# First mixture of experts: 71 tiles in one straight phase, six row buffers, a semaphore of its own for each linear layer's weights

## The chip, the cores and the metric

The program runs on one core of a Trainium2 chip. The metric is the device time of one execution in microseconds (us), from the first to the last instruction with what the launch adds around them. Three executions of the kernel before took 3117.57, 3125.11 and 3132.90 us, so the median is 3125.11 us.

## The reference, cut to what matters

The program is a two-layer language-model tower over 4 x 1024 tokens of width 256. Each layer is attention and then a mixture of experts. Only the first layer's mixture is changed in its code (the second loses its last, empty tile):

```python
def _L0_ffn_ref(x, Wg, bg, W1, b1, W2, b2):      # 8 experts, top 2, hidden width 1024
    gate_scores = jax.nn.softmax(x @ Wg + bg, axis=-1)
    topk_scores, topk_idx = jax.lax.top_k(gate_scores, TOP_K)
    topk_scores = topk_scores / (jnp.sum(topk_scores, axis=-1, keepdims=True) + 1e-08)
    onehot = jax.nn.one_hot(topk_idx, NUM_EXPERTS, dtype=x.dtype)
    combine_w = jnp.einsum('bsk,bske->bse', topk_scores, onehot)
    output = jnp.zeros_like(x)
    for e in range(NUM_EXPERTS):
        h = jax.nn.gelu(x @ W1[e] + b1[e])       # W1[e]: 256 x 1024
        y = h @ W2[e] + b2[e]                    # W2[e]: 1024 x 256
        output = output + y * combine_w[..., e:e + 1]
    return output
```

## The kernel before, in words

**Stages.** The program runs start, projections, attention and mixture for layer 0, and the last three again for layer 1. A stage is one or more phases. A phase (L60) takes its semaphores, lets each engine run its own list of instructions, and ends by waiting for all engines; then GpSimd (POOL) clears the semaphores (L71, L72) and a second barrier follows (L74). On POOL the end of a phase contains a DRAIN (recorded on L64).

**Mixture.** `route` (L1121) computes the gate, sorts the normed rows by expert into `x_rows` in DRAM with scatters issued by POOL, and writes `tile_table`: for each tile of 128 rows its expert (row 0), its first row (row 1), and whether its weights must be loaded (row 2; 0 where the tile two before, which used the same weight slot, had the same expert). Sorted by expert, at most 4096 x 2 / 128 + 7 = 71 tiles are needed (`tiles`, L107); for the second mixture 63. `combine` (L1699) then reads `y_rows` and adds the two choices of each token.

**`experts` (L1384) before the change.** A first phase holds one POOL iota (L1410), the row numbers for rows that have no target. Then a loop on all engines (`nc.Fori`, L1418) makes 3 passes; each pass is a phase of 24 tiles written out straight, 72 tiles in all (L108 to L110). For tile i of a pass:
- SP reads the tile's first row from the table and loads 128 rows into one of NX = 4 buffers (L1435), once the tile four before is done with it.
- PE runs `up(i)`, `turn(i + 1)`, `down(i)` in this order (L1479 to L1485). `turn` (L1447) transposes the rows; `up` (L1459) makes the 8 x 128 hidden values, 16 matmuls that are recorded as 32; `down` (L1472) makes the output, 8 matmuls recorded as 16. `up` first waits for the tile's weights (L1452).
- ScalarE (ACT) issues the weight loads and applies gelu (L1513). At the head of tile i it calls `load_w(i + 1)` (L1489): two values are read from the table, then it waits until `down(i - 1)` is done (L1495), then issues W1 (L1497) and W2 (L1500). Both count on one semaphore of the slot, and `up` waits for 32, that is for both. There are two slots. Where the table says that no load is needed, the DMA is issued with a false condition and moves nothing.
- VectorE (DVE) copies the transposed rows out of PSUM (L1525), computes the target rows (L1529) and adds the second bias to the output (L1548).
- POOL scatters the output rows to `y_rows` by an indirect DMA (L1558), and at the end of the pass waits for all of them (L1560).

The weight loads, the order that this study turns on:

```python
if i >= NW:
    act.wait_ge(y_full, i - NW + 1)                                             # L1495
act.dma_start(w1[:, i % NW], src1, cond=need).then_inc(w_in[i % NW], 16)        # L1497
act.dma_start(w2[:, i % NW], src2, cond=need).then_inc(w_in[i % NW], 16)        # L1500
...
pe.wait_ge(w_in[i % NW], (16 if layer else 32) * (i // NW + 1))                 # L1452, in up(i)
```

**`experts_narrow` (L1563)** serves the second mixture: one phase, no loop, 64 tiles, 12 row buffers. `experts` is called for layer 0 alone, so its branches for `layer` 1 are not used.

Of the kernel before, what the change touches and what calls it, by code (L numbers as in the profile page):

```python
# [23 lines left out]
P = 128  # L24
B, S, D = 4, 1024, 256
TILES = B * S // P
DT = D // P
# [71 lines left out]
class Expert:  # L99


    def __init__(self, experts, top, hidden, per, slots):
        self.E, self.top, self.F = experts, top, hidden
        self.FT = max(1, hidden // P)
        self.FP = min(P, hidden)
        self.cap = B * S + P
        self.tiles = B * S * top // P + experts - 1  # L107
        self.per, self.slots = per, slots  # L108
        self.passes = -(-self.tiles // self.per)
        self.NT = self.passes * self.per  # L110
        self.zero_row = experts * self.cap
        self.rows = self.zero_row + P
# [4 lines left out]
MOE0, MOE1 = Expert(8, 2, 1024, 24, 2), Expert(32, 1, 64, 32, 4)  # L117
# [1266 lines left out]
def experts(nc, t, a, layer, m, x):  # L1384

    E, FT, FP, F, NW = m.E, m.FT, m.FP, m.F, m.slots
    with ExitStack() as own:
        sb, ps = buffers(nc, own, f"experts{layer}")
        w1 = sb("w1", [P, NW, DT, F])
        w2 = None if layer else sb("w2", [FP, NW, FT, D])  # L1390
        b1 = x.b1
        KR = FP + 32 if layer else FP
        NX = 4 if layer == 0 else 8
        HB = 512 // P
        HBANKS = -(-FT // HB)
        xr = sb("x_tile", [P, NX, XW])
        target = sb("target_row", [P, NX], I32)
        spare = sb("spare_row", [P, m.per])
        xT = sb("xT_tile", [P, 2, DT, P])
        hT = sb("hidden", [KR, 2, FT, P])  # L1400
        y = sb("y_tile", [P, NX, D])
        psX = ps("x", [P, 2, 512])
        psH = ps("hidden", [FP, 2, 1024])
        psY = ps("y", [P, 2, 512])
        W1, _, W2, _ = (a[n] for n in EXPERT_NAMES[layer])
        with phase(nc) as (block,):

            @block.gpsimd
            def _(pool):
                pool.iota(spare[:], pattern=[[P, m.per]], base=m.top * B * S, channel_multiplier=1,  # L1410
                          allow_small_or_imprecise_dtypes=True)

            if layer:
                @block.vector
                def _(dve):
                    dve.memset(hT[FP:KR], 1.0)

        with nc.Fori(0, m.passes) as it:  # L1418
            names = ([f"w_in{i}" for i in range(NW)] + [f"x_in{i}" for i in range(NX)] +
                     [f"y_out{i}" for i in range(NX)] +  # L1420
                     ["turned", "xT_ready", "hidden_full", "hidden_ready", "y_full", "y_ready",
                      "target_ready"])
            with phase(nc, *names) as (block, *sems):
                w_in, x_in, y_out = sems[0:NW], sems[NW:NW + NX], sems[NW + NX:NW + 2 * NX]
                (turned, xT_ready, hidden_full, hidden_ready, y_full, y_ready,
                 target_ready) = sems[NW + 2 * NX:]

                @block.sync
                def _(sp):
                    def load_x(i):  # L1430
                        row = sp.value_load(t.table[0:1, 1, bass.ds(it * m.per + i, 1)], min_val=0, max_val=m.rows - P)
                        if i >= NX:
                            sp.wait_ge(turned, i - NX + 1)
                            sp.wait_ge(target_ready, i - NX + 1)
                        sp.dma_start(xr[:, i % NX, :], t.x_rows[layer][bass.ds(row, P), :]).then_inc(x_in[i % NX], 16)  # L1435

                    for i in range(m.per):
                        load_x(i)

                @block.tensor  # L1440
                def _(pe):
                    def turn(i):
                        pe.wait_ge(x_in[i % NX], 16 * (i // NX + 1))
                        if i >= 2:
                            pe.wait_ge(xT_ready, i - 1)
                        for dt in range(DT):
                            mm = pe.transpose(psX[:, i % 2, dt * P:(dt + 1) * P], xr[:, i % NX, dt * P:(dt + 1) * P],  # L1447
                                              t.ident[:])
                        mm.then_inc(turned, 1)

                    def up(i):
                        pe.wait_ge(w_in[i % NW], (16 if layer else 32) * (i // NW + 1))  # L1452
                        pe.wait_ge(xT_ready, i + 1)
                        for ft in range(FT):
                            if i >= 2 and ft % HB == 0:

                                pe.wait_ge(hidden_ready, FT * (i - 2) + min(ft + HB, FT))
                            for dt in range(DT):
                                mm = pe.matmul(psH[:, i % 2, ft * P:ft * P + P], w1[:, i % NW, dt, ft * P:ft * P + FP],  # L1459
                                               xT[:, i % 2, dt, :], start=(dt == 0), stop=(dt == DT - 1))  # L1460
                            if ft % HB == HB - 1 or ft == FT - 1:
                                mm.then_inc(hidden_full, 1)

                    def down(i):
                        if layer:
                            e = pe.value_load(t.table[0:1, 0, bass.ds(it * m.per + i, 1)], min_val=0, max_val=E - 1)
                        if i >= 2:
                            pe.wait_ge(y_ready, i - 1)
                        for ft in range(FT):
                            pe.wait_ge(hidden_ready, FT * i + ft + 1)  # L1470
                            w = x.w2[:, bass.ds(e, 1), :].rearrange("p o d -> p (o d)") if layer else w2[:, i % NW, ft, :]
                            mm = pe.matmul(psY[:, i % 2, 0:D], hT[:, i % 2, ft, :], w,  # L1472
                                           start=(ft == 0), stop=(ft == FT - 1))
                        mm.then_inc(y_full, 1)

                    ahead = layer
                    for i in range(1 + ahead):
                        turn(i)
                    for i in range(m.per + ahead):  # L1479
                        if i < m.per:  # L1480
                            up(i)
                        if i + 1 + ahead < m.per:
                            turn(i + 1 + ahead)
                        if i >= ahead:
                            down(i - ahead)  # L1485

                @block.scalar
                def _(act):
                    def load_w(i):  # L1489
                        if i >= m.per:  # L1490
                            return
                        e = act.value_load(t.table[0:1, 0, bass.ds(it * m.per + i, 1)], min_val=0, max_val=E - 1)
                        need = act.value_load(t.table[0:1, 2, bass.ds(it * m.per + i, 1)], min_val=0, max_val=1)
                        if i >= NW:
                            act.wait_ge(y_full, i - NW + 1)  # L1495
# [6 lines left out]
                    for i in range(NW - 1):  # L1502
                        load_w(i)
                    for i in range(m.per):
                        if not layer:
                            load_w(i + NW - 1)
# [320 lines left out]
```

## Time and profile before

| | |
|---|---|
| median of three executions | 3125.11 us (3117.57 to 3132.90) |
| profiled execution, its own time | 3131.19 us |
| its span, first to last instruction | 3129.5 us, 49429 instructions |
| mean granted TensorE clock | 0.876 of full speed |
| busy: PE, PEld | 2517.5 us (80%), 1608.3 us (51%) |
| busy: DVE, ACT, POOL | 1592.7 us (51%), 1287.3 us (41%), 482.1 us (15%) |
| first mixture's tiles | from 1082 to 1670 us of the span |

PE is the matrix engine, PEld its weight loads, SP the engine that issues most DMAs; a q behind an engine's name is its sequencer, which issues DMAs and branches. The busy shares are means over stages with different limits, so the first mixture has to be read by itself. The timeline lists instructions by their start on the span's clock; the figure in brackets is the engine's idle time before and what ended it. The wait view sums such idle times. All stages are separated by barriers, so a microsecond saved inside the mixture's phase moves everything behind it by as much.

### The profile page before, as it was taken

How to read it: one execution, taken by the hardware profiler on the slowest of the kernel's cores; microseconds unless marked ns; L12 is line 12 of the kernel's file. 1: busy time of each engine (PE TensorE's matmuls, PEld its weight loads, DVE VectorE, ACT ScalarE, POOL GpSimd, SP SyncE). 2: the span in 40 equal slices, each digit the busy share in tenths (PEclk: the TensorE clock that was granted, in tenths of full speed). 3: DMA queues.
4: the chain of work that ended last, by engine and by line, in shares of the span. 5: the costliest groups of instructions: out<-in, count | busy, mean ns of one | idle time of the engine just before them, and what ended most of it. 6: DMA issues, size and time to landing. Idle time of an engine off the chain costs nothing. (4 is left out here: it accounts for less than half of the span.)

```text
span 3129.5 us, 49429 instructions
## 1 busy us (share of the span) xinstructions
PE 2517.5 (80%) x17595; PEld 1608.3 (51%) x17597; DVE 1592.7 (51%) x2953; ACT 1287.3 (41%) x2751; POOL 482.1 (15%) x552
## 2 busy tenths in 40 slices
PE   4674999999965099898992959999999999983285
PEld 2341444444435098797992615555555555543253
DVE  4586666666624111111115567766776776715533
ACT  0341655555532032222221515655655665650032
POOL 7341000000002511111110000000000000001443
PEclk6785999999985599999996969999999999995577
DMA  4246433333201413322223573223223223005345
GB/s 113 82 138 138 71 63 63 64 65 63 42 9 48 141 59 101 113 90 84 89 86 115 182 155 56 37 38 65 37 40 63 38 42 62 17 12 119 95 152 186
DMA packets 216522, 252.79 MB, mean 81 GB/s; under 512 B 38412, under 2 KB 166748, under 8 KB 216149
## 3 DMA queue, kind: packets, MB, share of 16 engines
q1 hardware_dynamic: 175414, 171.57, 24.9%
q0 software_dynamic: 19872, 44.49, 4.4%
q10 hardware_dynamic: 20992, 33.56, 3.1%
q8 instruction: 144, 2.36, 0.3%
q14 instruction: 100, 0.82, 0.1%
HBM read 278.48 MB, written 88.00 MB: 117 GB/s over the span
## 5 line engine op out<-in xcount | busy, mean ns | idle before, releaser
L1047 ACT ACTIVATE attn_prob<-attn_ps_scores_and_out 128x512 f32<-128x512 f32 (+3 forms) x1792 | 883.2, 554 | 716.9 <-PE attn_ps_scores_and_out L970 318.2
L779 DVE CUSTOM_DVE_ANT_0 attn_junk<-attn_ps_aux,all_bias_strip 128x1024 bf16<-128x1024 f32 x512 | 617.2, 1224 | 218.5 <-PE attn_ps_aux L757 213.6
L757 PE MATMUL attn_ps_aux<-attn_k_rows,attn_q_rows 96*128 96x512 bf16 (+3 forms) x1792 | 529.9, 377 | 108.0 <-DMA attn_k_rows<-qk_parts 69.4
L960 PE MATMUL attn_ps_scores_and_out<-attn_q_rows,attn_k_rows 122*128 122x512 bf16 (+4 forms) x1792 | 584.0, 365 | 13.9 <-ACT attn_prob L1047 8.3
L773 DVE TENSOR_REDUCE attn_mx<-attn_ps_aux 128x1 f32<-128x640 f32 (+6 forms) x352 | 355.1, 1026 | 136.8 <-PE attn_ps_aux L760 132.6
L970 PE MATMUL attn_ps_scores_and_out<-all_band,all_ident_r 128*128 128x192 f32 (+2 forms) x1280 | 340.5, 360 | 0.0
L757 PEld LDWEIGHTS attn_ps_aux<-attn_k_rows,attn_q_rows 96*128 96x128 bf16 x1792 | 133.5, 100 | 396.1 <-issue 123.3
L1513 ACT ACTIVATE experts_hidden<-experts_ps_hidden,kept_b 128x128 f32<-128x128 f32 x576 | 164.4, 369 | 359.5 <-PE experts_ps_hidden L1459 359.4
L1459 PE MATMUL experts_ps_hidden<-experts_xT_tile,experts_w 128*128 128x128 f32 x2304 | 276.1, 279 | 24.6 <-DMA experts_w<-L_ffn_W 23.4
L1459 PEld LDWEIGHTS experts_ps_hidden<-experts_xT_tile,experts_w 128*128 128x128 f32 x2304 | 273.3, 195 | 33.0 <-DMA experts_w<-L_ffn_W 29.1
L970 PEld LDWEIGHTS attn_ps_scores_and_out<-all_band,all_ident_r 128*128 128x128 f32 x1280 | 245.0, 193 | 72.1 <-issue 0.8
L996 PE MATMUL attn_ps_scores_and_out<-attn_prob,attn_v 128*32 128x256 f32 x4096 | 274.9, 386 | 0.7 <-ACT attn_prob L1047 0.7
L1472 PE MATMUL experts_ps_y<-experts_w,experts_hidden 128*128 128x256 f32 x1152 | 260.8, 379 | 0.0
L960 PEld LDWEIGHTS attn_ps_scores_and_out<-attn_q_rows,attn_k_rows 122*128 122x128 bf16 (+1 forms) x1792 | 166.2, 99 | 171.7 <-ACT attn_prob L1047 55.9
L1472 PEld LDWEIGHTS experts_ps_y<-experts_w,experts_hidden 128*128 128x128 f32 x1152 | 213.3, 190 | 26.2
L793 POOL DMA_DIRECT2D attn_sums_folded<-attn_oT x32 | 23.0, 720 | 1300.7 <-ACT attn_oT L1037 1300.7
L1525 DVE COPY experts_xT_tile<-experts_ps_x 128x256 f32<-128x256 f32 x72 | 30.6, 425 | 332.0 <-PE experts_ps_x L1447 332.0
L987 PE MATMUL attn_ps_scores_and_out<-attn_prob,attn_v 128*32 128x512 f32 (+3 forms) x1536 | 168.5, 511 | 2.7 <-ACT attn_oT L1037 0.4
L996 PEld LDWEIGHTS attn_ps_scores_and_out<-attn_prob,attn_v 128*32 128x32 f32 x4096 | 107.1, 109 | 98.2 <-ACT attn_prob L1047 37.3
L1558 POOL DMA_INDIRECT y_rows<-experts_y_tile,experts_target_row x72 | 69.8, 970 | 514.8 <-DVE experts_y_tile L1548 514.8
L1548 DVE TENSOR_TENSOR experts_y_tile<-experts_ps_y,kept_b 128x256 f32<-128x256 f32 x72 | 30.6, 425 | 232.8 <-PE experts_ps_y L1472 232.8
L1347 POOL DMA_INDIRECT x_rows<-route_rows,route_pos_i x96 | 97.1, 1011 | 118.9 <-DVE route_pos_i L1283 90.6
(240 smaller groups left out, 2574.6 us busy)
## 6 DMA issues: line engine op xcount, KB each, us to landing
experts_w<-L_ffn_W ACTq DMA_DIRECT2D x144, 1024.0 KB
qk_parts<-proj_part SPq DMA_DIRECT2D x192, 128.0 KB, 2.3
attn_q_rows<-qk_parts SPq DMA_DIRECT2D x192, 128.0 KB, 4.1
attn_k_rows<-qk_parts SPq DMA_DIRECT2D x192, 128.0 KB, 6.5
v_rows<-proj_v_stage SPq DMA_DIRECT2D x16, 1024.0 KB, 4.8
attn_v<-v_rows SPq DMA_DIRECT2D x32, 512.0 KB, 8.1
combine_y_rows<-y_rows SPq DMA_DIRECT2D x24, 512.0 KB, 7.9
experts_x_tile<-x_rows SPq DMA_DIRECT2D x72, 128.5 KB, 2.1
```

The costliest lines, as they stand in the source:

```text
L757: mm = pe.matmul(cols[:, h, k0:k1], qst[g % G][0:PROD, j + h, qt * P:(qt + 1) * P], kst[g % G][0:PROD, j + h, k0:k1], start=True, stop=True)
L773: dve.tensor_reduce(mx[:, g % 2, c:c + (heads - 1) * KT + 1:KT], cols[:, :, 0:w], AX, ALU.max).then_inc(aux_free, 1)
L779: dve.tensor_tensor_reduce(junk[:, n % 4, :], bank, t.bias_strip[:, at:at + S], 1.0, NEG, ALU.add, ALU.max, mx[:, g % 2, c:c + 1]).then_in ...
L960: mm = pe.matmul(bank, kst[g % G][0:KS, j, kt * P:(kt + 1) * P], qst[g % G][0:KS, j, q0:q1], start=True, stop=True)
L970: mm = pe.matmul(bank[:, c0 - q0:c1 - q0], t.ident_r[:], t.band[i][:, c0 - o:c1 - o], start=False, stop=True, skip_group_check=True)
L987: mm = pe.matmul(acc[32 * j:32 * j + 32, at:512], v[:, g % 2, kt, 32 * j:32 * j + 32], prob[:, (n + j) % PROB_SLOTS, at:512], start=first, ...
L996: mm = pe.matmul(acc[32 * w:32 * w + 32, k * 256:(k + 1) * 256], v[:, g % 2, kt, 32 * j:32 * j + 32], by_w[:, w], start=(first and k == 0) ...
L1047: act.activation(prob[:, n % PROB_SLOTS, at:512], psS[:, n % S_SLOTS, at:512], ACT.Exp).then_inc(probs_ready, 1)
L1347: pool.indirect_dma_start(t.x_rows[layer], off, xk[k][:, half, j, :], None).then_inc(scattered, 16)
L1459: mm = pe.matmul(psH[:, i % 2, ft * P:ft * P + P], w1[:, i % NW, dt, ft * P:ft * P + FP], xT[:, i % 2, dt, :], start=(dt == 0), stop=(dt = ...
L1472: mm = pe.matmul(psY[:, i % 2, 0:D], hT[:, i % 2, ft, :], w, start=(ft == 0), stop=(ft == FT - 1))
L1513: act.activation(hT[0:FP, i % 2, ft, :], psH[:, i % 2, ft * P:(ft + 1) * P], ACT.Relu if layer else ACT.Gelu_apprx_tanh, bias=b1[:, bass.d ...
```

## The change

`experts` loses its loop: the iota goes into the phase, all NT = 71 tiles stand in one phase with static table positions, the row buffers become six, W1 and W2 of a slot get a semaphore each, and `load_w` waits for `up` of the tile two before (`hidden_full`) ahead of W1 and for `down` (`y_full`) only ahead of W2. `up` waits for W1 alone, `down` for W2. The table of the second mixture, too, has NT = 63 instead of 64 tiles. The order of work on each engine is otherwise that of before.

```diff
 class Expert:
-        self.per, self.slots = per, slots
-        self.passes = -(-self.tiles // self.per)
-        self.NT = self.passes * self.per
+        self.slots, self.NT = slots, self.tiles
...
-MOE0, MOE1 = Expert(8, 2, 1024, 24, 2), Expert(32, 1, 64, 32, 4)
+MOE0, MOE1 = Expert(8, 2, 1024, 2), Expert(32, 1, 64, 4)
...
-        with phase(nc) as (block,):
-            @block.gpsimd
-            def _(pool):
-                pool.iota(spare[:], pattern=[[P, m.per]], base=m.top * B * S, channel_multiplier=1,
...
-        with nc.Fori(0, m.passes) as it:
-            names = ([f"w_in{i}" for i in range(NW)] + [f"x_in{i}" for i in range(NX)] +
...
+    NX = 6
+        names = ([f"w1_in{i}" for i in range(NW)] + [f"w2_in{i}" for i in range(NW)] +
...
+        with phase(nc, *names) as (block, *sems):
...
+            def _(sp):
+                for i in range(NT):
+                    row = sp.value_load(t.table[0:1, 1, i:i + 1], min_val=0, max_val=m.rows - P)
+                    if i >= NX:
+                        sp.wait_ge(turned, i - NX + 1)
+                        sp.wait_ge(target_ready, i - NX + 1)
+                    sp.dma_start(xr[:, i % NX, :], t.x_rows[0][bass.ds(row, P), :]).then_inc(x_in[i % NX], 16)
...
+                def up(i):
+                    pe.wait_ge(w1_in[i % NW], 16 * (i // NW + 1))
...
+                def down(i):
+                    pe.wait_ge(w2_in[i % NW], 16 * (i // NW + 1))
...
+                def load_w(i):
+                    e = act.value_load(t.table[0:1, 0, i:i + 1], min_val=0, max_val=E - 1)
+                    need = act.value_load(t.table[0:1, 2, i:i + 1], min_val=0, max_val=1)
+                    src1 = W1[bass.ds(e, 1)].rearrange("o (dt d) f -> d (o dt) f", d=P)
+                    if i >= NW:
+                        act.wait_ge(hidden_full, HBANKS * (i - NW + 1))
+                    act.dma_start(w1[:, i % NW], src1, cond=need).then_inc(w1_in[i % NW], 16)
+                    src2 = W2[bass.ds(e, 1)].rearrange("o (ft f) d -> f (o ft) d", f=P)
+                    if i >= NW:
+                        act.wait_ge(y_full, i - NW + 1)
+                    act.dma_start(w2[:, i % NW], src2, cond=need).then_inc(w2_in[i % NW], 16)
+
+                for i in range(NW - 1):
+                    load_w(i)
+                for i in range(NT):
+                    if i + NW - 1 < NT:
+                        load_w(i + NW - 1)
...
+                dve.wait_ge(spare_ready, 1)
+                move(0)
...
-                    dve.wait_ge(target_ready, m.per)
-                    dve.tensor_scalar(spare[:], spare[:], float(m.per * P), None, ALU.add)
...
+                pool.iota(spare[:], pattern=[[P, NT]], base=m.top * B * S, channel_multiplier=1,
+                          allow_small_or_imprecise_dtypes=True).then_inc(spare_ready, 1)
+                for i in range(NT):
...
+                for s in range(NX):
+                    pool.wait_ge(y_out[s], 16 * len(range(s, NT, NX)))
```

## Rows read from the trace of the kernel before

**Rows 1.** Who waited for whom, 1080 to 1670 us: total us, times, longest us.

```profile
PE experts_ps_hidden L1459 <- DMA experts_w<-L_ffn_W: 23.4, 10, 8.8
```

**Rows 2.** Busy us (instructions) of PE, PEld, DVE, ACT, POOL; PEclk, DMA share, GB/s.

```profile
1094.00:1274.00 180.00, 176.25 (x1198) 164.90 (x1198) 21.44 (x71) 56.07 (x193) 22.33 (x23) 0.99 0.26 86
```

**Rows 3.** Timeline, DVE, output of tiles at L1548: start us, us, [idle before].

```profile
1103.38 0.42 DVE L1548 TENSOR_TENSOR experts_y_tile<-experts_ps_y,kept_b 128x256 f32<-128x256 f32 x1 [3.17 <-PE experts_ps_y L1472]
...
1110.63 0.42 DVE L1548 TENSOR_TENSOR experts_y_tile<-experts_ps_y,kept_b 128x256 f32<-128x256 f32 x1 [3.07 <-PE experts_ps_y L1472]
...
1273.63 0.42 DVE L1548 TENSOR_TENSOR experts_y_tile<-experts_ps_y,kept_b 128x256 f32<-128x256 f32 x1 [6.60 <-PE experts_ps_y L1472]
...
1294.40 0.42 DVE L1548 TENSOR_TENSOR experts_y_tile<-experts_ps_y,kept_b 128x256 f32<-128x256 f32 x1 [3.17 <-PE experts_ps_y L1472]
...
1467.61 0.42 DVE L1548 TENSOR_TENSOR experts_y_tile<-experts_ps_y,kept_b 128x256 f32<-128x256 f32 x1 [6.60 <-PE experts_ps_y L1472]
...
1489.00 0.42 DVE L1548 TENSOR_TENSOR experts_y_tile<-experts_ps_y,kept_b 128x256 f32<-128x256 f32 x1 [3.17 <-PE experts_ps_y L1472]
...
1663.47 0.42 DVE L1548 TENSOR_TENSOR experts_y_tile<-experts_ps_y,kept_b 128x256 f32<-128x256 f32 x1 [6.60 <-PE experts_ps_y L1472]
```

**Rows 4.** Instructions of L1418, the loop: ns min/median/max, first and last start.

```profile
L1418 PEldq COMPARE_BRANCH  x1: 3324/3324/3324, 1280.4 to 1280.4; - x1
```

**Rows 5.** Instructions of L64, POOL, a pass's end and the narrow phase's end.

```profile
L64 POOLq DRAIN  x1: 2013/2013/2013, 1667.3 to 1667.3; - x1
...
L64 POOLq DRAIN  x1: 5281/5281/5281, 3095.2 to 3095.2; - x1
```

**Rows 6.** Timeline from 1080.5 us, the first pass begins.

```profile
1080.87 0.15 POOL L1410 IOTA experts_spare_row<- 128x24 f32 x1 [7.76 <-DVEq L64]
1082.59 5.18 SPq L1435 DMA_DIRECT2D experts_x_tile<-x_rows  x5
1083.54 0.44 ACTq L1497 DMA_DIRECT2D experts_w<-L_ffn_W  x1
...
1094.18 1.23 PE L1459 MATMUL experts_ps_hidden<-experts_xT_tile,experts_w 128*128 128x128 f32 x4 [8.81 <-DMA experts_w<-L_ffn_W]
...
1099.52 3.71 PE L1472 MATMUL experts_ps_y<-experts_w,experts_hidden 128*128 128x256 f32 x16
```

**Rows 7.** Timeline from 2983.8 us, the second mixture's phase begins.

```profile
2983.89 0.18 POOL L1688 IOTA narrow_spare_row<- 128x64 f32 x1 [16.95 <-POOLq L74]
...
2984.59 1.50 SPq L1597 DMA_DIRECT2D narrow_x_tile<-x_rows  x2
```

**Rows 8.** Busy time by stretch, as rows 2, from 1083 us.

```profile
1083.00:1088.70 5.70, 0.69 (x2) 0.29 (x2) 0.49 (x2) 0.00 (x0) 0.00 (x0) 0.50 0.74 253
1083.00:1093.00 10.00, 0.69 (x2) 0.29 (x2) 0.49 (x2) 0.00 (x0) 0.00 (x0) 0.50 0.89 311
```

**Rows 9.** The page's DMA issues: times, KB each, us to landing.

```profile
experts_w<-L_ffn_W ACTq DMA_DIRECT2D x144, 1024.0 KB
...
experts_x_tile<-x_rows SPq DMA_DIRECT2D x72, 128.5 KB, 2.1
```

**Rows 10.** Timeline, ACT and PE, a change of expert at 1166 to 1180 us.

```profile
1168.72 0.40 ACTq L1497 DMA_DIRECT2D experts_w<-L_ffn_W  x1
...
1172.15 1.14 ACT L1513 ACTIVATE experts_hidden<-experts_ps_hidden,kept_b 128x128 f32<-128x128 f32 x4 [0.61 <-PE experts_ps_hidden L1459]
1175.97 0.38 ACTq L1497 DMA_DIRECT2D experts_w<-L_ffn_W  x1
...
1177.12 3.06 PE L1459 MATMUL experts_ps_hidden<-experts_xT_tile,experts_w 128*128 128x128 f32 x25 [1.44 <-DMA experts_w<-L_ffn_W]
```

**Rows 11.** Timeline, POOL, two tiles of the second mixture.

```profile
3087.02 0.97 POOL L1694 DMA_INDIRECT y_rows<-narrow_y_tile,narrow_target_row  x1 [0.46 <-DVE narrow_target_row L1677]
3088.45 0.97 POOL L1694 DMA_INDIRECT y_rows<-narrow_y_tile,narrow_target_row  x1 [0.46 <-DVE narrow_target_row L1677]
```

**Rows 12.** DMA queues, 1080 to 1670 us: packets, MB, share of 16 engines.

```profile
q8 instruction: 32, 0.52, 0.3%
```

More of the change, by code:

```diff
@@ L99, with __init__ @@
 class Expert:
-    def __init__(self, experts, top, hidden, per, slots):
+    def __init__(self, experts, top, hidden, slots):
         self.E, self.top, self.F = experts, top, hidden
@@ L1381, in _, with experts @@
                 sp.wait_ge(kept_in, 80 if layer else 32)
-def experts(nc, t, a, layer, m, x):
-    E, FT, FP, F, NW = m.E, m.FT, m.FP, m.F, m.slots
+def experts(nc, t, a, m, x):
+    E, FT, F, NW, NT = m.E, m.FT, m.F, m.slots, m.NT
+    HB = 512 // P
+    HBANKS = FT // HB
+    NX = 6
     with ExitStack() as own:
-        sb, ps = buffers(nc, own, f"experts{layer}")
+        sb, ps = buffers(nc, own, "experts")
         w1 = sb("w1", [P, NW, DT, F])
[L1390 to L1395, printed above, removed]
+        w2 = sb("w2", [P, NW, FT, D])
@@ L1396, in experts @@
         xr = sb("x_tile", [P, NX, XW])
         target = sb("target_row", [P, NX], I32)
-        spare = sb("spare_row", [P, m.per])
+        spare = sb("spare_row", [P, NT])
         xT = sb("xT_tile", [P, 2, DT, P])
-        hT = sb("hidden", [KR, 2, FT, P])
+        hT = sb("hidden", [P, 2, FT, P])
         y = sb("y_tile", [P, NX, D])
         psX = ps("x", [P, 2, 512])
-        psH = ps("hidden", [FP, 2, 1024])
+        psH = ps("hidden", [P, 2, 1024])
         psY = ps("y", [P, 2, 512])
-        W1, _, W2, _ = (a[n] for n in EXPERT_NAMES[layer])
@@ new lines, in _ @@
+                pool.iota(spare[:], pattern=[[P, NT]], base=m.top * B * S, channel_multiplier=1,
+                          allow_small_or_imprecise_dtypes=True).then_inc(spare_ready, 1)
+                for i in range(NT):
+                    pool.wait_ge(target_ready, i + 1)
+                    pool.wait_ge(y_ready, i + 1)
+                    off = bass.IndirectOffsetOnAxis(ap=target[:, i % NX:i % NX + 1], axis=0)
+                    pool.indirect_dma_start(t.y_rows[0], off, y[:, i % NX, :], None).then_inc(y_out[i % NX], 16)
@@ L1780, in mixture @@
                 else:
-                    experts(nc, t, a, layer, m, x)
+                    experts(nc, t, a, m, x)
             combine(nc, t, a, layer, m, out)
```

199 lines of the change are left out of this document (69 added, 130 removed).

## The prediction

> **What bounds the kernel now.** The stages are separated by barriers, so I read only the first mixture. The view of who waited for whom comes first: inside the stage PE, the engine that everything else waits for, waits for weights 23.4 us in 10 waits, the longest 8.8 us at the very start [rows 1]. The view by stretch then says that within a pass PE is busy 176.25 of 180 us at a granted clock of 0.99 (the 2.4 GHz level) [rows 2]: a tile costs what its matmuls cost, and no other engine matters as long as it keeps up. What is left to win is the time in which PE has no tile. The timeline of the outputs (DVE, L1548) measures that best, because there is exactly one per tile. An undisturbed step is 1110.63 - 1103.38 = 7.25 us. The first output comes at 1103.38, the last at 1663.47, which is 560.1 us for 71 steps [rows 3]. Within a pass the 23 steps take 170.3, 173.2 and 174.5 us, where 23 x 7.25 is 166.8: late weights cost 3.5 + 6.5 + 7.7 = 17.7 us in all. From the last output of a pass to the first of the next it takes 20.8 and 21.4 us instead of 7.25, so the two turns of the loop cost 13.5 + 14.1 = 27.7 us [rows 3].
>
> **The loop and the 72nd tile.** With 71 tiles in one phase, the first and last output are 70 steps apart, 70 x 7.25 = 507.5 us if no wait is left: 560.1 - 507.5 = 52.6 us less (27.7 for the turns, 17.7 for the weight waits, 7.25 for the tile). A turn contains the landing of the last rows, POOL's DRAIN, two barriers, PE's branch back (3.32 us at the first turn) [rows 4] and the wait for new rows. None of that has a successor inside the stage, so I count it in full.
>
> **What is given back at the end.** POOL's DRAIN grows with the indirect DMAs that its phase issued. It took 2.01 us after a pass of 24, and 5.28 us after the second mixture's 64 [rows 5]. That is (5.28 - 2.01) / 40 = 0.082 us each, so after 71 it takes 5.28 + 7 x 0.082 = 5.85 us, where the last pass pays 2.01. All engines wait for it before `combine`, so it is on the path: 3.8 us back. Its other bound is zero, if the DRAIN did not go by their number; two phases that differ as their counts do speak against that.
>
> **The start.** Two things move. First, the phase with the iota and the loop's set-up go. From the iota to the first row load it takes 1082.59 - 1080.87 = 1.7 us now [rows 6], and 0.7 us in the second mixture, whose phase already has the new form [rows 7]. ACT's first weight load should move as SP's does: 1.0 us. The iota itself (0.15 us) now runs beside the first row load; DVE waits for it, but needs the rows first. Second, `up(0)` waits for W1 alone. W1 is issued at 1083.54 and `up(0)` starts at 1094.18 with both weights there [rows 6]. Each is 1024 KB (1.05 MB), a tile of rows 128.5 KB (0.13 MB) [rows 9]. By 1088.7 the queues had moved 5.7 x 253 = 1.44 MB [rows 8], which is W1 and three tiles of rows. So W1 alone has landed near 1088.7, and with the earlier issue near 1087.7: 6.4 us earlier. It then matters whether W2 is there when `down(0)` wants it. `down(0)` started at 1099.52, 5.3 us after `up(0)` [rows 6], so it will ask for W2 near 1093.0. Before, W2 had landed by 1094.18, so by about 1093.2 now; with six row buffers two more tiles of rows (0.26 MB) come in front of it, 0.7 us at the (3.11 - 1.44) MB / 4.3 us = 388 GB/s between 1088.7 and 1093 [rows 8]. That may cost about half a microsecond, and I take 6.0 us. The ends are 1.0 (W1 lands no earlier than W2) and 6.4.
>
> **The changes of expert.** Each expert's weights are loaded twice, into both slots. At the change shown, W1 is issued at 1168.72 and PE gets both at 1177.12 after a wait of 1.44 us, that is, it wanted them at 1175.68 [rows 10]. After the change W1 is issued as soon as ACT has issued the gelu of the tile before and read two values. Gelu ends at 1173.3 in this step; for the reads I allow 0.7 us, what SP takes from the iota to its load [rows 7]; the load of before went out at 1175.97 [rows 10]. That is 2 us earlier. The new wait for `hidden_full` costs nothing, since the gelu before it in ACT's list has waited for the same count. W1 then has 9 us for 1.05 MB, where both together took 8.4. W2 goes out at the old place or 0.4 us earlier and is needed only by `down`, after all of `up`. Behind ACT's wait for `y_full` stands the next gelu, as before; it needs the `up` that follows the same `down`, and only one weight issue (0.4 us) instead of two now stands between. So I count all 17.7 us (within the 52.6). The bounds are 0 and 17.7.
>
> Row buffers: PE waits for rows only at the start of a pass, a row load lands in 2.1 us [rows 9] against a step of 7.25, so six instead of four gain nothing. POOL, DVE and SP have slack of the same kind.
>
> **The second mixture** loses one tile: 3088.45 - 3087.02 = 1.4 us [rows 11], and 0.08 us of DRAIN: 1.5 us.
>
> **Sum.** 52.6 + 6.0 + 1.5 - 3.8 = 56.3 us. On the profiled execution, 3131.19 us, that gives 3074.9. This execution lies 6.1 us above the median of the three, so for a median I take 3125.1 - 56.3 = 3068.8, say **3069 us**.
>
> **The order of two loads.** Is W1 there before W2? By 1093.0 the queues had moved 10 x 311 = 3.11 MB [rows 8], more than W1, W2 and five tiles of rows (2.76 MB), and still `up(0)` waited until 1094.18: part of the second slot's load ran ahead of the end of the first's. The 1.44 MB at 1088.7 say nothing of which bytes they were. The Trainium skill (DMA: Bandwidth & Descriptors, section "Two DMAs through the same engine are not ordered") states that descriptors start in order but are pipelined, and that nothing orders transfers across the 16 engines; by that alone W1's semaphore could come as late as W2's, and the sum would be the one of the first rival.
>
> **Rivals.** *The split semaphore brings nothing* (the change does not do what it says): W1 completes only with W2. Then the start gains 1.0 instead of 6.0 (3074 us), and at the worst the weight waits stay too: 3069 + 5.0 + 17.7 = 3092 us. For it speaks the overlap above. Against it: even the pair takes 8.4 us at a change of expert, and W1 gets 9. Chance 0.13.
>
> *Instructions arrive late* (the slower side). 71 tiles written out must be brought in from DRAM as they run. The stage's q8 carries 32 packets of 16 KB [rows 12]. If PE stood at each as it did at the branch back, 3.32 us [rows 4], the stage would lose 32 x 3.32 = 106 us, and the time would be 3069 + 106 = 3175 us. It decides from 56.3 / 3.32 = 17 such stops on; with 22 the kernel is slower by over 0.5%. Against it: a pass is already 24 tiles written out, with many packets inside it, and PE is busy 98% of the pass [rows 2]. Chance 0.03 for slower by over 0.5%, and 0.03 that such stops (13 to 21 of them) just eat the gain.
>
> **Numbers.** 0.5% is 15.6 us, about what a measurement of this kernel can tell from no change. My forecast of 3069 us has 0.81; with the bounds of the start and a spread of the runs of 8 us to either side it covers 3057 to 3080. The first rival reaches up to 3092. A range of 3056 to 3088 leaves out its upper end and the second rival, less than 2 in 10. Faster 0.94 (forecast and first rival), same 0.03, slower 0.03.
>
> **What would show it.** Right: 71 outputs at L1548's place, 70 steps in about 507 us and none over 7.5; the first `up` 6 us after W1's issue instead of 10.6; a DRAIN of 5.85 us before `combine`; the second mixture's outputs 63. Wrong: steps of 9 us at the changes of expert (first rival), idle PE without a releaser every second or third tile (second rival), a DRAIN of 2 us (then 3.8 us more are won), or `down` waiting for W2, which would mean that the wait has only moved.

## The result, and the profile after

The changed kernel took **3069.76 us** (median of 6 executions, 3063.13 to 3076.52) where the kernel before took 3127.55 us on the same chip (6 executions, 3113.11 to 3132.90). The ratio is 0.9823, with an interval of 0.9804 to 0.9841: 57.8 us less. Measured again later it took 3073.11 us (5 executions, ratio 0.9835, 0.9811 to 0.9859).

| | before | after |
|---|---|---|
| profiled execution, its own time | 3131.19 us | 3065.63 us |
| its span | 3129.5 us, 49429 instructions | 3063.9 us, 48850 instructions |
| granted TensorE clock | 0.876 | 0.879 |
| busy: PE, PEld | 2517.5, 1608.3 us | 2494.0, 1597.0 us |
| first mixture, POOL's iota to combine's first row load | 589.39 us | 533.68 us |
| first output after the iota | 22.52 us | 16.16 us |
| first to last output | 560.09 us (71 steps) | 506.92 us (70 steps) |
| last output to combine's first row load | 6.79 us | 10.60 us |

The last three rows add up to the stage (the mixture's tiles, from the iota to `combine`'s first row load), and the stage gained 55.7 us. It ends with these loads, before and after:

```profile
1670.26 0.94 SPq L1751 DMA_DIRECT2D combine_y_rows<-y_rows  x2
```

```profile
1609.90 3.11 SPq L1716 DMA_DIRECT2D combine_y_rows<-y_rows  x5
```

The lines that answer to [rows 1] to [rows 6], [rows 10] and [rows 12]:

Who waited for whom, PE, 1080 to 1610 us (total us, times, longest us):

```profile
PE experts_ps_hidden L1440 <- DMA experts_w<-L_ffn_W: 3.5, 1, 3.5
```

Of the ten waits of [rows 1] one is left, the very first. No line of this view has `down` (L1451) waiting for a weight.

Timeline, DVE, outputs of tiles at L1513, the first two, three in the middle and the last:

```profile
1092.38 0.42 DVE L1513 TENSOR_TENSOR experts_y_tile<-experts_ps_y,kept_b 128x256 f32<-128x256 f32 x1 [3.24 <-PE experts_ps_y L1451]
1099.62 0.42 DVE L1513 TENSOR_TENSOR experts_y_tile<-experts_ps_y,kept_b 128x256 f32<-128x256 f32 x1 [3.07 <-PE experts_ps_y L1451]
...
1251.77 0.42 DVE L1513 TENSOR_TENSOR experts_y_tile<-experts_ps_y,kept_b 128x256 f32<-128x256 f32 x1 [3.07 <-PE experts_ps_y L1451]
1259.36 0.42 DVE L1513 TENSOR_TENSOR experts_y_tile<-experts_ps_y,kept_b 128x256 f32<-128x256 f32 x1 [3.43 <-PE experts_ps_y L1451]
1266.26 0.42 DVE L1513 TENSOR_TENSOR experts_y_tile<-experts_ps_y,kept_b 128x256 f32<-128x256 f32 x1 [3.07 <-PE experts_ps_y L1451]
...
1599.31 0.43 DVE L1513 TENSOR_TENSOR experts_y_tile<-experts_ps_y,kept_b 128x256 f32<-128x256 f32 x1 [6.60 <-PE experts_ps_y L1451]
```

A step is 1099.62 - 1092.38 = 7.24 us, and 70 of them take 1599.31 - 1092.38 = 506.93 us. One single step is over 7.3 us (7.59, ending at 1259.36, where the prediction wanted none over 7.5), and the next is shorter by as much (6.90), so it cost nothing.

Busy us (instructions) of PE, PEld, DVE, ACT, POOL, then PEclk, DMA share, GB/s, in one long stretch of the tiles:

```profile
1088.00:1268.00 180.00, 180.00 (x1241) 169.54 (x1240) 22.91 (x75) 56.91 (x201) 23.87 (x25) 1.00 0.29 93
```

In [rows 2] it was 176.25 of 180 us. In this stretch PE is never without work, and the steps outside it are as long, so from the first output on the stage is at the speed of its matmuls.

Timeline, the start of the phase:

```profile
1076.22 0.20 POOL L1517 IOTA experts_spare_row<- 128x71 f32 x1 [7.93 <-POOLq L74]
1076.91 12.79 SPq L1419 DMA_DIRECT2D experts_x_tile<-x_rows  x8
1077.76 0.44 ACTq L1470 DMA_DIRECT2D experts_w<-L_ffn_W  x1
1078.30 0.46 ACTq L1474 DMA_DIRECT2D experts_w<-L_ffn_W  x1
...
1083.19 5.20 PE L1440 MATMUL experts_ps_hidden<-experts_xT_tile,experts_w 128*128 128x128 f32 x32 [3.53 <-DMA experts_w<-L_ffn_W]
...
1088.54 1.75 PE L1451 MATMUL experts_ps_y<-experts_w,experts_hidden 128*128 128x256 f32 x7
```

W1 is issued 1.54 us after the iota (2.67 in [rows 6]), and `up(0)` starts 5.43 us after that issue (10.64 in [rows 6]). `down(0)` follows 5.35 us later, as before: W2 was there.

Timeline, ACT, two tiles around a change of expert:

```profile
1153.89 1.14 ACT L1487 ACTIVATE experts_hidden<-experts_ps_hidden,kept_b 128x128 f32<-128x128 f32 x4 [0.64 <-PE experts_ps_hidden L1440]
1155.60 0.40 ACTq L1470 DMA_DIRECT2D experts_w<-L_ffn_W  x1
1157.47 0.39 ACTq L1474 DMA_DIRECT2D experts_w<-L_ffn_W  x1
```

The `up` that uses this W1:

```profile
1164.52 3.73 PE L1440 MATMUL experts_ps_hidden<-experts_xT_tile,experts_w 128*128 128x128 f32 x32
```

So W1 has 8.9 us (the prediction said 9).

Instructions of L64, POOL, the end of the phase (ns min/median/max, first and last start):

```profile
L64 POOLq DRAIN  x2: 46/2952/5857, 1603.2 to 1609.9; - x2
```

The long one of the two is the end of the phase: 5.86 us for 71 indirect DMAs, where a pass of 24 paid 2.01 [rows 5].

DMA queues, 1080 to 1610 us (packets, MB, share):

```profile
q8 instruction: 28, 0.46, 0.3%
```

71 tiles written out bring in no more instruction packets than 72 in a loop did [rows 12].

**Beside the stage.** The profiled executions differ by 65.6 us, 9.9 more than the stage. 4.7 us of it lie ahead of the iota, where nothing was changed, and 5.2 behind combine's first load, with the second mixture's tile in them. The same changed kernel, profiled again, reached its iota 10.4 us later (1086.65 instead of 1076.22); the granted clock from 365 to 895 us was 0.97 there and 0.98 in the first profile, which goes the same way but need not be all of it. In that second profile first to last output is 506.92 us again, but the stage took 535.61 us instead of 533.68, all of the difference ahead of the first output. So the experiments below are read by the stage and by first to last output, and only then by the time.

### The profile page after: what moved, and what is told of

The parts are those of the page before. It is cut to its first block and busy times, and to the rows that moved or that the text cites. A ratio compares the mean times of both kernels' runs of the same rounds, so it can differ in the third digit from the quotient of the medians.

```text
span 3063.9 us, 48850 instructions
## 1 busy us (share of the span) xinstructions
PE 2494.0 (81%) x17539; PEld 1597.0 (52%) x17539; DVE 1589.9 (52%) x2943; ACT 1280.8 (42%) x2738; POOL 480.2 (16%) x550
## 5 line engine op out<-in xcount | busy, mean ns | idle before, releaser
L1440 PEld LDWEIGHTS experts_ps_hidden<-experts_xT_tile,experts_w 128*128 128x128 f32 x2272 | 266.1, 193 | 7.6 <-DMA experts_w<-L_ffn_W 3.9
L1440 PE MATMUL experts_ps_hidden<-experts_xT_tile,experts_w 128*128 128x128 f32 x2272 | 266.6, 276 | 3.5 <-DMA experts_w<-L_ffn_W 3.5
L1451 PE MATMUL experts_ps_y<-experts_w,experts_hidden 128*128 128x256 f32 x1136 | 257.0, 379 | 0.0
L958 PEld LDWEIGHTS attn_ps_scores_and_out<-attn_q_rows,attn_k_rows 122*128 122x128 bf16 (+1 forms) x1792 | 165.2, 98 | 167.7 <-ACT attn_prob L1045 54.8
L1451 PEld LDWEIGHTS experts_ps_y<-experts_w,experts_hidden 128*128 128x128 f32 x1136 | 210.3, 190 | 25.8
L1513 DVE TENSOR_TENSOR experts_y_tile<-experts_ps_y,kept_b 128x256 f32<-128x256 f32 x71 | 30.2, 425 | 222.2 <-PE experts_ps_y L1451 222.2
```

Source lines behind the costliest of these rows:

```text
L958: mm = pe.matmul(bank, kst[g % G][0:KS, j, kt * P:(kt + 1) * P], qst[g % G][0:KS, j, q0:q1], start=True, stop=True)
L1451: mm = pe.matmul(psY[:, i % 2, 0:D], hT[:, i % 2, ft, :], w2[:, i % NW, ft, :], start=(ft == 0), stop=(ft == FT - 1))
```

## The experiments

**Theory A:** the terms of the prediction's sum hold one by one, and the waits go because `up` no longer waits for W2. **Its rivals:** the waits go because W1 is issued 2 us earlier, or the split brings little, and one phase without a loop is nearly everything. Each expectation says which other reading its run is to tell apart.

### One semaphore again, in one phase

```diff
-                    pe.wait_ge(w1_in[i % NW], 16 * (i // NW + 1))
+                    pe.wait_ge(w1_in[i % NW], 32 * (i // NW + 1))
...
                 def down(i):
-                    pe.wait_ge(w2_in[i % NW], 16 * (i // NW + 1))
...
-                        act.wait_ge(hidden_full, HBANKS * (i - NW + 1))
+                        act.wait_ge(y_full, i - NW + 1)
...
-                    if i >= NW:
-                        act.wait_ge(y_full, i - NW + 1)
-                    act.dma_start(w2[:, i % NW], src2, cond=need).then_inc(w2_in[i % NW], 16)
+                    act.dma_start(w2[:, i % NW], src2, cond=need).then_inc(w1_in[i % NW], 16)
```

> The changed kernel, but with the old rule for the weights: one semaphore for both, both loads behind down of the tile two before. The stage is measured from POOL's iota to the first load of combine: 533.7 us in the changed kernel. Theory (the weight waits and the late first tile go with the split, not with the loop): the waits at the changes of expert come back, 17.7 us, and the first output comes some 5.2 us later, so the stage takes about 557 us (554 to 560) and the kernel 23 us more than the changed one, about 3093 us. Rival (the loop made the weights late, straight code does without the split): 534 to 540 us.

Measured: 3095.72 us (4 executions, 3086.03 to 3102.79), ratio 0.9873 (0.9831 to 0.9915). First to last output 522.78 us, 15.9 more than with the split; W1's issue to `up(0)` 9.10 us instead of 5.43; stage 554.42 us. PE's waits, 1095 to 1640 us:

```profile
PE experts_ps_hidden L1440 <- DMA experts_w<-L_ffn_W: 18.7, 10, 7.2
```

The ten waits of [rows 1] are back, in a phase without a loop. So the loop's end alone is not nearly everything: of the stage's 55.7 us the split, with the earlier issue of W1, carries 554.42 - 533.68 = 20.7 (18.8 against the second profile of the changed kernel).

### The split, with W1 issued late

```diff
-                        act.wait_ge(hidden_full, HBANKS * (i - NW + 1))
+                        act.wait_ge(y_full, i - NW + 1)
                     act.dma_start(w1[:, i % NW], src1, cond=need).then_inc(w1_in[i % NW], 16)
...
-                    if i >= NW:
-                        act.wait_ge(y_full, i - NW + 1)
                     act.dma_start(w2[:, i % NW], src2, cond=need).then_inc(w2_in[i % NW], 16)
```

> The changed kernel, two semaphores, but W1 is issued behind down of the tile two before, as W2 is: no earlier issue. Theory A (that up waits for W1 alone is enough): W1 alone has 7.25 us from its issue and lands in 5 to 6, so no step is longer than 7.3 us, the first output is as early as in the changed kernel and the stage stays at 533.7 us (533 to 535). Theory B (W1 needs the earlier issue too, as the prediction argued with 9 us against 8.4): steps of 8 to 9 us at the seven changes of expert, the stage takes 540 to 551 us.

Measured: 3060.03 us in one execution; first to last output 506.92 us, as in the changed kernel; stage 534.97. PE's waits, 1078 to 1605 us, and ACT around a change of expert:

```profile
PE experts_ps_hidden L1440 <- DMA experts_w<-L_ffn_W: 3.5, 1, 3.5
```

```profile
1154.41 1.14 ACT L1485 ACTIVATE experts_hidden<-experts_ps_hidden,kept_b 128x128 f32<-128x128 f32 x4 [0.63 <-PE experts_ps_hidden L1440]
1158.22 0.40 ACTq L1470 DMA_DIRECT2D experts_w<-L_ffn_W  x1
1158.71 0.43 ACTq L1472 DMA_DIRECT2D experts_w<-L_ffn_W  x1
```

W1 goes out 3.81 us after the start of the gelu group before it instead of 1.71: the earlier issue is worth 2.1 us, as predicted, and it buys nothing. The split does it alone: 554.42 - 534.97 = 19.5 us of the stage against the kernel with one semaphore, which issues W1 at the same late place.

### W1 early, but `up` waits for both

```diff
 def up(i):
     pe.wait_ge(w1_in[i % NW], 16 * (i // NW + 1))
+    pe.wait_ge(w2_in[i % NW], 16 * (i // NW + 1))
...
 def down(i):
-    pe.wait_ge(w2_in[i % NW], 16 * (i // NW + 1))
```

> The changed kernel, W1 issued early as there, but up waits for W1 and W2. Theory A (the split wait does it all): the first output comes 5.2 us later and the waits at the changes of expert come back nearly whole: stage 550 to 557 us. Theory B (the earlier issue does as much): W1 goes 2 us ahead of W2, so the pair lands up to 2 us earlier, the common wait of 1.4 to 1.9 us vanishes and only the start is lost: stage 538 to 543 us.

Measured: 3074.45 us in one execution; first to last output 513.33 us (+6.4), W1's issue to `up(0)` 9.30 us, stage 545.00. That lies between the two ranges expected, so neither reading holds as it was put: without the split the earlier issue takes back 15.9 - 6.4 = 9.5 us of the waits and leaves the rest. W1's first issue and `up(0)`:

```profile
1080.93 0.44 ACTq L1470 DMA_DIRECT2D experts_w<-L_ffn_W  x1
```

```profile
1090.23 2.05 PE L1441 MATMUL experts_ps_hidden<-experts_xT_tile,experts_w 128*128 128x128 f32 x8 [7.30 <-DMA experts_w<-L_ffn_W]
```

One of the long steps, W2's issue on ACT and PE's `up`:

```profile
1290.33 0.38 ACTq L1474 DMA_DIRECT2D experts_w<-L_ffn_W  x1
```

```profile
1299.64 3.81 PE L1441 MATMUL experts_ps_hidden<-experts_xT_tile,experts_w 128*128 128x128 f32 x32 [1.78 <-issue]
```

`up` stands until 9.3 us after W2's issue. (The view says "issue" and not the DMA, since there are two waits in a row; what `up` waits for here and not in the changed kernel is W2.) In the changed kernel `down` asks for W2 after `up`, some 3.8 us later: at 1164.52 + 3.8 = 1168.3, 10.8 us after the issue at 1157.47. So, by this one step, W2 now has an estimated 1.5 us to spare; that is the narrowest place seen.

### The loop kept, only the split added

The kernel before, with its three passes, 72 tiles and four buffers:

```diff
-                        pe.wait_ge(w_in[i % NW], (16 if layer else 32) * (i // NW + 1))
+                        pe.wait_ge(w_in[i % NW], 16 * (i // NW + 1))
...
                     def down(i):
+                        pe.wait_ge(w2_in[i % NW], 16 * (i // NW + 1))
...
-                            act.wait_ge(y_full, i - NW + 1)
+                            act.wait_ge(hidden_full, HBANKS * (i - NW + 1))
...
-                            act.dma_start(w2[:, i % NW], src2, cond=need).then_inc(w_in[i % NW], 16)
+                            if i >= NW:
+                                act.wait_ge(y_full, i - NW + 1)
+                            act.dma_start(w2[:, i % NW], src2, cond=need).then_inc(w2_in[i % NW], 16)
```

> The kernel before, with its loop of 3 passes of 24 tiles and four buffers, and only the weight loads changed: a semaphore each for W1 and W2, W1 issued after the up of two tiles before. Theory A (the gains add): the waits inside the passes go, so each pass has 23 steps in 166.6 us, 500 us in all instead of 518; the two turns of the loop stay, but up(0) of each pass now waits only for W1, if at all; the first output comes 5 us earlier after the iota. Stage about 589.4 - 17.7 - 5.2 = 566.5 us, median about 3127.5 - 23 = 3104.5 us, ratio 0.993. Rival B (the waits come back at the turns, because W1 of a pass's first tile must be loaded afresh there anyway and the turn waits for it): turns of over 21 us, stage near 575 or more.

Measured: 3099.96 us (5 executions, 3095.22 to 3114.04), ratio 0.993 (0.9898 to 0.9962). Outputs, the first of all, the last of the first pass, the first of the second and the last of all:

```profile
1094.05 0.42 DVE L1551 TENSOR_TENSOR experts_y_tile<-experts_ps_y,kept_b 128x256 f32<-128x256 f32 x1 [3.12 <-PE experts_ps_y L1473]
...
1260.46 0.42 DVE L1551 TENSOR_TENSOR experts_y_tile<-experts_ps_y,kept_b 128x256 f32<-128x256 f32 x1 [6.60 <-PE experts_ps_y L1473]
1281.95 0.42 DVE L1551 TENSOR_TENSOR experts_y_tile<-experts_ps_y,kept_b 128x256 f32<-128x256 f32 x1 [3.20 <-PE experts_ps_y L1473]
...
1636.40 0.42 DVE L1551 TENSOR_TENSOR experts_y_tile<-experts_ps_y,kept_b 128x256 f32<-128x256 f32 x1 [6.60 <-PE experts_ps_y L1473]
```

First to last output 542.35 us: 17.7 less than the 560.09 of before. That this is the weight waits of the prediction to the tenth is in part luck: inside the passes 18.7 us went (517.9 to 499.2), and the two turns, which stay, were 1.0 us longer together (21.49 and 21.62 us, where they took 20.77 and 21.39). The stage is 567.79 us. So the gains add, and with or without a loop the split is worth about the same: 589.39 - 567.79 = 21.6 us here, 20.7 above.

### Two straight phases

The changed kernel with `for first, NT in ((0, 36), (36, 35)):` around its one phase (the table is read at `first + i`), so that one turn comes back without a branch on the engines.

> The changed kernel cut into two straight phases of 36 and 35 tiles, without a loop on the engines. It has one turn (last rows scattered, DRAIN, two barriers, first rows and weights again), but no branch back. Theory A (the turn is the price, the branch is hidden beside the row load): from the last output of the first phase to the first of the second about 20 us instead of 7.25, so +13 us; the last DRAIN falls to about 2.9 us (-2.9), the stage is about 533.7 + 10 = 544 us. Rival B (the branch back, 3.3 to 4.0 us, is a large part of a turn): the gap is about 16 to 17 us and the stage about 540 us.

Measured: 3073.54 us in one execution, stage 545.28 us, first to last output 520.35, the turn 20.88 us. The chain of the turn: the last output of the first phase; POOL's DRAIN; then iota, rows, the first `up`; the first output of the second:

```profile
1346.61 0.42 DVE L1514 TENSOR_TENSOR experts_y_tile<-experts_ps_y,kept_b 128x256 f32<-128x256 f32 x1 [6.60 <-PE experts_ps_y L1452]
```

```profile
L64 POOLq DRAIN  x1: 2999/2999/2999, 1350.5 to 1350.5; - x1
```

```profile
1354.27 0.17 POOL L1518 IOTA experts_spare_row<- 128x35 f32 x1 [5.51 <-POOLq L74]
1354.97 17.25 SPq L1420 DMA_DIRECT2D experts_x_tile<-x_rows  x9
...
1357.07 0.69 PE L1429 MATMUL experts_ps_x<-all_ident,experts_x_tile 128*128 128x128 f32 x2 [10.61 <-DMA experts_x_tile<-x_rows]
...
1358.44 5.23 PE L1441 MATMUL experts_ps_hidden<-experts_xT_tile,experts_w 128*128 128x128 f32 x32 [0.68 <-DVE experts_xT_tile L1497]
...
1367.49 0.42 DVE L1514 TENSOR_TENSOR experts_y_tile<-experts_ps_y,kept_b 128x256 f32<-128x256 f32 x1 [3.07 <-PE experts_ps_y L1452]
```

Up to the DRAIN 3.9 us (the last scatter's landing in it), the DRAIN 3.0, then 1.5 until the rows are asked for, 2.1 until they are there, 1.4 for transposes and copy, and 9.05 from `up` to the output, where a step of a tile is 7.24; PE stood 10.6 us, and the first `up` after it took 5.23 us instead of 3.73, at a granted clock of 0.68 (1358 to 1363.4 us) between the two levels. In the looped kernel above the branch on PE takes as long as in [rows 4] or longer (min/median/max of three, the shortest leaves the loop):

```profile
L1418 PEldq COMPARE_BRANCH  x3: 79/3789/4121, 1267.3 to 1643.3; - x3
```

and yet its first turn of 21.49 us is only 0.6 us longer, or 1.6 with the DRAINs of 24 and 36 DMAs made equal. The branch starts at 1267.3 there, SP asks for rows at 1268.48, and PE's first transpose starts at 1271.14: most of the branch lies beside the load. The branch took 3.79 us there and so ends at 1271.1, just as that transpose starts, 2.66 us after the rows were asked for (2.10 in the straight phases): its last half microsecond may well have been waited for. The price of a turn is the emptying and refilling and not, but for at most some 1.6 us, the jump; rival B, with a gap of 16 to 17 us, is refuted.

### The 72nd tile, and four buffers

```diff
-        self.slots, self.NT = slots, self.tiles
+        self.slots, self.NT = slots, self.tiles + (top == 2)
```

> The changed kernel with the 72nd, empty tile put back. Theory A: first to last output 506.9 + 7.25 = 514.2 us, POOL's last DRAIN 5.86 + 0.08 = 5.94 us, the stage 541.0 us (within 1.5). Rival: an empty tile costs less than a full one, because its scatter and its rows are all dropped: then clearly under 514 us.

Measured: 3066.25 us in one execution; first to last output 514.17 us (+7.25), stage 542.09, and POOL's DRAIN, now after 72 DMAs:

```profile
L64 POOLq DRAIN  x1: 5939/5939/5939, 1608.9 to 1608.9; - x1
```

The empty tile costs a full step, and one more DMA makes the DRAIN 5.939 - 5.857 = 0.082 us longer. The single time lies below the changed kernel's median, since the other stages scatter by as much as is sought here; the stage shows it all the same. The other edit is `NX = 6` to `NX = 4`:

> The changed kernel with four row buffers, as before, instead of six. Theory A (row buffers gain nothing, since a row load lands in about 2 us against a step of 7.25 us): first to last output 506.9 us as with six, the stage (POOL's iota to the first load of combine) 533.7 us, within 1.5 us for the time at which the clock rises at its start; time within 10 us of 3070 us. Rival: with four buffers POOL's scatter of four tiles before comes late for the output buffers, then single steps over 7.6 us and more than 507.5 us between first and last output.

Measured: 3075.09 us in one execution, first to last output 506.92 us, stage 534.53. The two extra buffers gain nothing.

### The DRAIN paid earlier

```diff
                     pool.indirect_dma_start(t.y_rows[0], off, y[:, i % NX, :], None).then_inc(y_out[i % NX], 16)
+                    if i < NT - 1:
+                        pool.drain()
```

> The changed kernel with one more DRAIN on POOL after each scatter of the stage but the last, where POOL waits 6 us anyway. Theory (a DRAIN takes about 0.08 us for each indirect DMA since the DRAIN before): the last one falls from 5.86 to 0.1 to 0.2 us, and the stage from 533.7 to 528 us. Rival (its time belongs to the phase's end or to the number of DMAs of the phase, whatever was drained before): it stays at 5.9 us and the stage at 533.7 us or above.

Measured: 3070.89 us in one execution; stage 529.37, first to last output 506.92 us, last output to combine's first load 4.85 us instead of 10.60. The new drains (L1525) and the one at the phase's end (L64, the longer of two):

```profile
L1525 POOLq DRAIN  x70: 2423/2717/7321, 1106.5 to 1606.4; - x70
...
L64 POOLq DRAIN  x2: 40/82/123, 1616.4 to 1617.3; - x2
```

0.12 us instead of 5.86, so 5.75 us are won at the stage's end and the step is the same (the first output came 1.4 us later than in the first profile of the changed kernel). The one time, which scatters by more, doesn't show it. A DRAIN right behind its scatter takes 2.7 us in the median; POOL has 6.28 us of idle time in each step to hide it.

### A version that beats both

The same, and two drains in the second mixture, whose POOL has little time (0.46 us in a step of 1.43 [rows 11]):

```diff
                     pool.indirect_dma_start(t.y_rows[1], off, y[:, i % NX, :], None).then_inc(y_out[i % NX], 16)
+                    if i in (20, 41):
+                        pool.drain()
```

> The changed kernel with POOL's drain() after each scatter of the first mixture but the last, and after the scatters of tiles 20 and 41 of the second. Theory (the DRAIN at a phase's end costs 0.082 us for each indirect DMA since the last DRAIN, and this can be paid earlier where POOL has time): the last DRAIN of the first mixture 0.12 us instead of 5.86, that of the second 21 x 0.082 = 1.7 us instead of 5.2; first to last output 506.9 us as before; in the second mixture the steps right after a drain are late by some 3 us but are made up for by the output buffers. Time 5.7 + 3.5 = 9.2 us below the changed kernel measured beside it, about 3061 against 3070 us. Rival: in the second mixture POOL has only 0.46 us of slack in a step of 1.43 us, so the drains move the whole chain: then that part gives nothing and the time falls by 5.7 us only.

> The changed kernel once more, beside the one with the drains: about 3070 us, ratio to before 0.982. Its stages other than the first mixture give the scatter from run to run: first to last output again 506.9 us, the stage 533.7 us (within 1.5), while the sum of the other stages may differ by up to 10 us from the other profile.

Measured, five executions each on the same chip: **3061.57 us** (3060.89 to 3065.90), ratio to before 0.9802 (0.9782 to 0.9822), against 3073.11 us for the changed kernel (3067.94 to 3081.45), 11.5 us less where 9.2 were expected. The ranges of these runs don't meet, but the first six executions of the changed kernel, with a median of 3069.76, reached down to 3063.13. The second mixture's two drains (L1663) and the DRAIN at its end in the kernel with the drains, and POOL's scatters around its first drain:

```profile
L1663 POOLq DRAIN  x2: 3735/3831/3927, 2967.9 to 2997.7; - x2
...
L64 POOLq DRAIN  x2: 52/908/1763, 3030.4 to 3033.8; - x2
```

```profile
2968.08 0.97 POOL L1661 DMA_INDIRECT y_rows<-narrow_y_tile,narrow_target_row  x1 [0.62 <-DVE narrow_target_row L1644]
2972.55 0.97 POOL L1661 DMA_INDIRECT y_rows<-narrow_y_tile,narrow_target_row  x1 [3.50 <-DVE narrow_target_row L1644]
2973.83 0.97 POOL L1661 DMA_INDIRECT y_rows<-narrow_y_tile,narrow_target_row  x1 [0.30 <-issue]
2975.11 0.97 POOL L1661 DMA_INDIRECT y_rows<-narrow_y_tile,narrow_target_row  x1 [0.30 <-issue]
```

1.76 us instead of 5.20. After the drain POOL is 3 us late, then takes a tile every 1.28 us instead of 1.43. At 0.15 us a tile it needs all of the some 20 tiles up to the next drain, or to the end, to catch up, so by this estimate the phase would bear hardly more than two such drains; the 12 output buffers carry the other engines over it. First to last scatter takes 90.96 us, and 90.90 us in the kernel with drains in the first mixture alone, whose first steps are as long: nothing was lost. From the last scatter to combine's first load it takes 6.09 us instead of 9.06. So 5.7 + 3.0 = 8.7 us are accounted for, and the other 2.8 us of the difference of the medians are within the scatter. The rival (5.7 only) is refuted by the 3.0 and by the equal scatters.

## Why the prediction was right, point by point

It said 3069 us in a range of 3056 to 3088; the median was 3069.76. That these meet within 1 us is luck: the forecast started from 3125.1 us, where six executions of the kernel before gave 3127.55, and took off 56.3 us, where 57.8 were measured, and 54.6 the second time (3127.73 to 3073.11). For the stage its terms come to 52.6 + 6.0 - 3.8 = 54.8 us; the two profiles gave 55.7 and 53.8. By its own steps:

- **The loop, the waits and the empty tile:** 52.6 us predicted, 560.09 - 506.92 = 53.2 measured. The parts hold one by one: the waits 17.7 (the loop kept, split added: 18.7 inside the passes), the empty tile 7.25 (72 tiles: 7.25), and the two turns 27.7 (one turn between straight phases: 20.88 - 7.24 = 13.6). The step of 7.25 taken from before was 7.24.
- **The start:** 6.0 predicted, 22.52 - 16.16 = 6.4 measured, of which 1.1 by the iota's phase and set-up (1.0 predicted) and 5.2 by `up` waiting for W1 alone (5.4 less 0.5 predicted). `down` found W2 there, so the half microsecond given back did not occur. In the second profile the start gained 22.52 - 18.10 = 4.4 us only: the sum had no term for the clock of the first tile, which is told at the end.
- **The order of two loads**, where the prediction was least sure: issued back to back on one queue, W1 was complete when `up(0)` started, 5.4 us after its issue (5.3 to 5.9 us in the eight straight kernels' profiles with a semaphore for W1 alone), while with both loads required `up(0)` started 9.1 and 9.3 us after it. The Trainium skill (DMA: Bandwidth & Descriptors, section "Two DMAs through the same engine are not ordered") promises no such order; in these runs the first was done some 3.7 us ahead of the second, and how far the two overlap they do not show. A semaphore of its own makes use of that without relying on it.
- **The changes of expert:** the waits went as counted, and W1 is issued 2.1 us earlier as counted, but the reason given was incomplete. The prediction said that W1 goes because it has 9 us where the pair took 8.4. Issued late, W1 has about 7 and is still in time. What took the waits away is that `up` does not wait for W2; moving W1's wait to `hidden_full` was not needed.
- **The DRAIN:** 5.85 us predicted, 5.86 measured; last output to combine +3.8 predicted, 10.60 - 6.79 = 3.8 measured.
- **The second mixture:** 1.5 us predicted, not measurable: from first to last, its scatters took 92.3 and 98.8 us for 64 tiles and from 88.3 to 98.6 for 63, because the first steps are at the clock's lower level for a different time in each execution (2.6 us a step instead of 1.43; with four row buffers the first 18 us ran at a granted clock of 0.50, in the second profile of the changed kernel the first 11 us at 1.00).
- **First rival** (the split brings nothing, 3074 to 3092): refuted, since `up(0)` starts 5.43 us after W1's issue and no wait is left at the changes of expert. With one semaphore and the late issue the kernel took 3095.72 us, a little above the rival's upper end: the waits were 15.9 us (17.7 in the rival) and `up(0)` came 3.7 us later after W1's issue (5.0).
- **Second rival** (instructions arrive late, 3175): refuted; PE is busy 180.00 of 180 us, and 70 steps took 506.9. The Trainium skill (Runtime: NRT & Kernel Launch, section "Instruction fetch mechanics") says that straight code is fetched ahead, mostly hidden, while a branch taken to code that is not at hand stalls. The traces agree for PE, with 3.3 to 4.1 us at its branch and no such stall in 71 straight tiles; on the other engines the same branch took under 0.1 us (0.04 to 0.07). That the branch is most of a turn's price, as one might conclude, the two straight phases show to be wrong.

Forecast and measurement agree better than they deserve: the steps of the stage are right to about 1 us each, and to 2 us for the start, while the time of one execution scatters by 7 us to either side.

## What to carry to other kernels

Where one semaphore stands for two loads, ask when each consumer needs its own: splitting it was worth some 19.5 us here, with nothing issued earlier. A phase boundary costs the emptying and refilling (some 13 to 14 us beyond a step here), and taking the branch alone away would have saved at most some 1.6 of them. Cost the end of a phase too: on POOL it grew with the scatters issued, and could be paid ahead of time where POOL was idle.

## What the runs showed of the hardware that was not expected

- **POOL's DRAIN is linear in the indirect DMAs since the last one:** 24: 2.01, 36: 3.00, 63: 5.20, 64: 5.28, 71: 5.86, 72: 5.94 us, 0.082 us each, and 0.12 us after a single one. It can be paid in pieces, but a drain inside the phase costs more: 2.7 us right behind one scatter, 3.7 to 3.9 us behind 21, where a phase's last DRAIN, behind the wait for the scatters, takes 0.12 and 1.76. It seems to stand until the scatter just issued is through; no run takes that apart further.
- **The clock at the start of the stage:** in the two profiles of the changed kernel the 5.5 us from the first `up` on ran at granted clocks of 0.72 and 0.50, and from `up(0)` to `down(0)` it took 5.35 and 6.83 us. That is 1.5 of the 1.9 us between the stages of the same kernel (533.68 and 535.61 us); the rest is W1, which `up(0)` had 5.43 and 5.94 us after its issue. In the other kernels in one straight phase this way takes from 5.48 to 6.72 us, so the stages above are comparable to some 1.5 us and no better. The two stretches, as [rows 2]:

```profile
1083.00:1088.50 5.50, 5.31 (x34) 5.18 (x34) 0.00 (x0) 1.76 (x3) 0.00 (x0) 0.72 1.07 395
```

```profile
1094.00:1099.50 5.50, 5.36 (x25) 5.36 (x26) 0.00 (x0) 1.44 (x2) 0.00 (x0) 0.50 1.07 399
```
